# Two transformer layers on one core: score steps in twos and the four value steps of a pair as one group, in a new order of all units

## The diff under test

All times in the three tables are new, and so is the order of every engine's steps. `sm` has two times for its four steps instead of four, and `av` one for its four; a new table `TOGETHER` says how many steps share a time, and steps of one time follow each other in the list. The instructions of each step are the same. `True` is the first layer, `False` the second. Key times modulo 17.0 show where a step falls within the repeating pair.

```diff
 PAIR_TIMES = {
     True: {
...
-        "sm": (5.767, 7.05, 8.349, 10.212),
-        "max": (4.621, 6.113, 7.045, 11.909),
-        "exp": (6.789, 6.838, 8.233, 8.831, 9.42, 12.593, 12.594, 17.798),
+        "sm": (4.42, 13.507),
+        "max": (7.815, 8.69, 12.906, 13.558),
+        "exp": (8.013, 9.657, 9.968, 10.508, 14.009, 14.277, 14.405, 14.406),
...
-        "t": (21.872, 22.797, 23.753, 24.307, 24.345, 25.423, 25.845, 26.416),
-        "tc": (22.216, 23.711, 23.751, 23.918, 24.135, 26.097, 26.263, 26.676),
-        "av": (29.155, 29.319, 29.394, 29.967),
+        "t": (21.596, 21.625, 22.951, 22.955, 23.073, 23.306, 23.821, 25.724),
+        "tc": (20.232, 20.561, 20.697, 20.8, 22.226, 22.883, 23.163, 24.626),
+        "av": (28.985,),
...
     False: {
...
-        "sm": (5.049, 7.364, 13.191, 14.074),
-        "max": (5.893, 9.128, 15.173, 15.811),
-        "exp": (8.263, 9.732, 9.879, 11.582, 15.911, 15.998, 16.502, 18.275),
+        "sm": (0.378, 8.072),
+        "max": (-0.807, 2.009, 8.934, 9.65),
+        "exp": (1.997, 2.717, 5.719, 5.747, 12.298, 13.057, 13.515, 14.166),
...
-        "t": (22.578, 23.109, 23.645, 23.885, 25.104, 25.66, 28.406, 30.752),
-        "tc": (22.41, 23.168, 23.253, 24.784, 25.747, 26.58, 28.563, 32.084),
-        "av": (25.689, 26.112, 31.768, 32.784),
+        "t": (21.908, 22.231, 22.428, 22.925, 22.927, 23.222, 23.471, 24.877),
+        "tc": (20.561, 22.23, 22.312, 22.463, 22.543, 22.609, 23.566, 25.207),
+        "av": (31.813,),
...
+TOGETHER = {"sm": 2, "av": 4}
...
         for g in range(UNITS * PAIRS):
             for name, times in PAIR_TIMES[g < B * PAIRS].items():
+                n = TOGETHER.get(name, 1)
                 for i, t in enumerate(times):
-                    add(t + PERIOD * g, name, g, *([i] if len(times) > 1 else []))
+                    for j in range(n):
+                        add(t + PERIOD * g, name, g, *([n * i + j] if n * len(times) > 1 else []))
```

More of the change, by code:

```diff
@@ L108 @@
-        "t": (21.872, 22.797, 23.753, 24.307, 24.345, 25.423, 25.845, 26.416),
-        "tc": (22.216, 23.711, 23.751, 23.918, 24.135, 26.097, 26.263, 26.676),
-        "av": (29.155, 29.319, 29.394, 29.967),
-        "o": (32.178,),
+        "q": (-19.613,),
+        "rot_q": (-18.076,),
+        "hi_q": (-10.477,),
+        "lo_q": (-13.953,),
+        "k": (-9.811,),
+        "rot_k": (-8.703,),
+        "hi_k": (-3.82,),
+        "lo_k": (-3.782,),
+        "sm": (4.42, 13.507),
+        "max": (7.815, 8.69, 12.906, 13.558),
@@ L112 @@
+        "exp": (8.013, 9.657, 9.968, 10.508, 14.009, 14.277, 14.405, 14.406),
+        "recip": (21.517,),
+        "spread": (21.481,),
+        "r": (30.676,),
+        "rc": (30.38,),
+        "t": (21.596, 21.625, 22.951, 22.955, 23.073, 23.306, 23.821, 25.724),
+        "tc": (20.232, 20.561, 20.697, 20.8, 22.226, 22.883, 23.163, 24.626),
+        "av": (28.985,),
+        "o": (31.427,),
     },
     False: {
[L114 to L117, removed]
@@ L118 @@
-        "hi_k": (-1.163,),
-        "lo_k": (-1.085,),
-        "sm": (5.049, 7.364, 13.191, 14.074),
-        "max": (5.893, 9.128, 15.173, 15.811),
-        "exp": (8.263, 9.732, 9.879, 11.582, 15.911, 15.998, 16.502, 18.275),
[L123 to L126, removed]
-        "t": (22.578, 23.109, 23.645, 23.885, 25.104, 25.66, 28.406, 30.752),
-        "tc": (22.41, 23.168, 23.253, 24.784, 25.747, 26.58, 28.563, 32.084),
-        "av": (25.689, 26.112, 31.768, 32.784),
@@ L130 @@
-        "o": (37.864,),
+        "q": (-9.577,),
+        "hi_q": (-10.606,),
+        "lo_q": (-9.04,),
+        "k": (-5.151,),
+        "hi_k": (-4.568,),
+        "lo_k": (-5.058,),
+        "sm": (0.378, 8.072),
+        "max": (-0.807, 2.009, 8.934, 9.65),
+        "exp": (1.997, 2.717, 5.719, 5.747, 12.298, 13.057, 13.515, 14.166),
+        "recip": (13.973,),
+        "spread": (14.016,),
+        "r": (26.664,),
+        "rc": (26.783,),
+        "t": (21.908, 22.231, 22.428, 22.925, 22.927, 23.222, 23.471, 24.877),
@@ L131 @@
+        "tc": (20.561, 22.23, 22.312, 22.463, 22.543, 22.609, 23.566, 25.207),
+        "av": (31.813,),
+        "o": (31.107,),
     },
@@ L134 @@
     True: {
[L135 to L178, removed]
+        "norm0": (-40.892,),
+        "root0": (-36.45, -34.203, -33.574, -32.998),
+        "normalise0": (-27.618,),
+        "turn0": (-24.423,),
@@ new lines @@
+        "shift0": (-23.405,),
+        "high0": (-22.104,),
+        "low0": (-24.757,),
+        "v": (-14.195, -13.951, 0.134, 1.745, 17.497, 33.667, 48.169, 82.915),
+        "bias0": (17.871,),
+        "out": (154.059, 157.259, 157.267, 157.393),
+        "res0": (156.313,),
+        "norm1": (156.831,),
+        "root1": (156.97, 157.179, 158.446, 159.323),
+        "normalise1": (159.878,),
+        "bias1": (218.561,),
+        "turn1": (162.598,),
+        "shift1": (161.012,),
+        "high1": (161.219,),
@@ new lines @@
+        "low1": (160.954,),
+        "load": (142.779,),
+        "cq": (166.106, 166.402, 170.469, 178.22, 189.369, 198.61, 208.339, 209.135),
+        "rot_cq": (163.677, 164.04, 170.268, 179.649, 187.454, 196.084, 203.475, 205.764),
+        "cs": (171.296, 185.847, 204.455, 217.5),
+        "turn_c": (171.945, 187.117, 203.466, 213.873),
+        "cmax": (175.848, 187.567, 206.796, 215.075),
+        "csub": (170.766, 186.937, 205.335, 212.431),
+        "cexp": (182.933, 195.943, 213.45, 217.71),
@@ new lines @@
+        "csum": (181.866, 196.023, 213.239, 217.723),
+        "cnorm": (184.384, 201.302, 212.575, 213.856),
+        "turn_p": (194.841, 211.941, 218.392, 219.118),
+        "cout": (221.665, 222.227, 224.488, 224.931),
+        "res1": (223.964,),
+        "norm2": (224.01,),
+        "root2": (224.74, 225.776, 227.357, 227.376),
+        "normalise2": (228.844,),
+        "bias2": (254.605,),
+        "turn2": (233.585,),
+        "shift2": (231.671,),
+        "high2": (234.342,),
+        "low2": (231.884,),
@@ L179 @@
+        "gate": (236.784, 237.375, 250.834, 252.787),
+        "gelu": (236.381, 238.767, 251.107, 251.484),
+        "fout": (254.95, 255.282, 256.617, 256.973),
+        "res2": (256.858,),
     },
     False: {
[L181 to L223, removed]
+        "norm0": (-36.659,),
+        "root0": (-31.55, -28.628, -28.391, -23.74),
@@ new lines @@
+        "normalise0": (-22.132,),
+        "turn0": (-18.127,),
+        "shift0": (-19.306,),
+        "high0": (-19.079,),
+        "low0": (-13.219,),
+        "v": (14.213, 14.688, 28.093, 28.132, 52.784, 53.102, 79.323, 80.969),
+        "bias0": (92.502,),
+        "out": (153.5, 153.525, 156.232, 156.468),
+        "res0": (152.882,),
+        "norm1": (154.87,),
+        "root1": (156.566, 157.19, 157.401, 158.138),
+        "normalise1": (165.894,),
+        "bias1": (200.582,),
+        "turn1": (169.56,),
@@ new lines @@
+        "shift1": (168.858,),
+        "high1": (170.344,),
+        "low1": (162.882,),
+        "cs": (175.348, 181.448, 189.337, 189.887),
+        "turn_c": (174.83, 179.656, 188.571, 188.935),
+        "cmax": (177.802, 181.763, 190.582, 195.196),
+        "csub": (168.01, 168.365, 177.878, 190.292),
+        "cexp": (183.367, 188.523, 194.325, 198.129),
+        "csum": (183.633, 184.944, 196.482, 197.411),
+        "cnorm": (170.729, 175.473, 196.508, 197.378),
+        "turn_p": (188.151, 188.522, 198.352, 203.126),
@@ new lines @@
+        "cout": (200.63, 201.773, 206.409, 207.392),
+        "res1": (206.446,),
+        "norm2": (206.762,),
+        "root2": (208.122, 209.276, 209.292, 210.262),
+        "normalise2": (210.583,),
+        "bias2": (219.777,),
+        "turn2": (212.349,),
+        "shift2": (212.781,),
+        "high2": (216.854,),
+        "low2": (208.571,),
+        "gate": (218.992, 220.139, 220.492, 232.826),
+        "gelu": (220.571, 220.69, 222.134, 238.674),
+        "up": (220.113, 223.881, 224.969, 234.125),
@@ L224 @@
+        "hid": (216, 222.276, 222.527, 238.07),
+        "fout": (239.72, 240.723, 241.84, 241.919),
+        "res2": (242.686,),
     },
@@ L226 @@
 ONCE_TIMES = {
-    ("ada", 0): (-135.703,),
-    ("vecs", 0): (-38.502,),
+    ("ada", 0): (-530.193,),
+    ("vecs", 0): (-102.109,),
     ("whi",): (
-        -170.45, -115.08, -108.143, -99.113, -24.843, -23.245, -15.399, -0.08, 31.431, 450.087, 467.537, 485.052,
-        528.964, 554.804, 556.83, 613.961, 614.7),
+        -128.744, -74.091, -62.816, -26.702, -23.958, -14.715, -14.354, -4.314, 17.22, 443.558, 498.715, 501.786,
+        539.546, 542.556, 543.448, 611.413, 636.079),
     ("wlo",): (
-        -50.114, -18.362, -10.586, -9.605, -0.436, 0.373, 10.575, 17.723, 30.693, 471.542, 475.305, 530.379,
-        540.968, 584.696, 592.755, 656.263, 657.896),
@@ L235 @@
[L235 to L267, removed]
+        -103.887, -48.519, -25.33, -21.345, -19.59, 3.768, 4.982, 19.585, 23.602, 479.407, 510.393, 517.129,
+        539.352, 548.564, 584.04, 644.913, 735.417),
```

(33 more changed lines are left out.)

## What the kernel has to compute

```python
def attention(x, ctx, Wq, Wk, Wv, Wo, bo):          # 16 heads of 64
    q, k, v = heads(x @ Wq), heads(ctx @ Wk), heads(ctx @ Wv)
    # first layer only: q, k = rope(q), rope(k)
    a = softmax(einsum('bihd,bjhd->bhij', q, k) * 64 ** -0.5)
    return einsum('bhij,bjhd->bihd', a, v).reshape(...) @ Wo + bo

h = ada_ln(x, cond);  x = attention(h, h, ...) + x
h = ada_ln(x, cond);  x = attention(h, context, ...) + x
h = ada_ln(x, cond);  x = ff(h) + x                 # gelu; gated in the second layer
```

## Where the time went without the edit

| | |
|---|---|
| time, median of 3 runs | 1305.99 us (1301.68 to 1308.82) |
| the profiled execution's own time | 1308.69 us |
| its span | 1306.9 us |
| TensorE matmuls (PE) busy | 1191.7 us (91%) |
| ScalarE (ACT) busy | 887.9 us (68%) |
| VectorE (DVE) busy | 807.4 us (62%) |
| GpSimd (POOL) busy | 526.5 us (40%) |
| chain of work that ended last | PE 73%, DVE 12%, issue 5%, ACT 5%, POOL 3% |
| transposes of the probabilities, L984 | 289.8 us, 2048 |
| value matmuls, L1009 | 244.4 us, 1024 records |
| score matmuls, L973, three passes | 130.7, 103.6 and 103.1 us, 512 each |
| exponentials, L1212 | 353.4 us, 512 |
| copies of transposed probabilities, L1222 | 281.4 us, 512 |

### One profiled run, no edit

How to read it: one execution, slowest core, us unless ns; L and a number is a source line. 1 busy time by engine, 2 the same in 40 slices (tenths; PEclk the granted TensorE clock), 3 DMA queues, 4 the chain that set the end, 5 groups by cost and what they waited for, 6 DMA issues and landing times.

```text
span 1306.9 us, 20304 instructions
## 1 busy us (share of the span) xinstructions
PE 1191.7 (91%) x7102; PEld 762.6 (58%) x7102; DVE 807.4 (62%) x1595; ACT 887.9 (68%) x1971; POOL 526.5 (40%) x444
## 2 busy tenths in 40 slices
PE   5799998898988989888999899999999999999965
PEld 4466565465654556645556466665666666665644
DVE  4645747785477845777645865485648664674443
ACT  2577767469665687655976678679777878678711
POOL 2655546964469645596511721031013201221021
PEclk9799999999989999998999999999999999999976
DMA  5222000000000000000000002300000000000000
GB/s 182 77 76 72 21 1 25 1 2 9 2 9 1 1 1 9 9 16 3 1 25 10 25 9 46 69 1 9 9 1 1 9 9 1 1 2 1 9 1 9
DMA packets 37316, 24.80 MB, mean 19 GB/s; under 512 B 18656, under 2 KB 31328, under 8 KB 37216
## 3 DMA queue, kind: packets, MB, share of 16 engines
q1 hardware_dynamic: 36640, 22.45, 6.1%
q10 hardware_dynamic: 576, 1.05, 0.2%
HBM read 17.20 MB, written 6.29 MB: 18 GB/s over the span
## 4 chain that ended last, share of the span: by engine, by line
PE 73%; DVE 12%; issue 5%; ACT 5%; POOL 3%; DMA 1%; SPq 0%; DVEq 0%; POOLq 0%; ACTq 0%
PE pj_bank L984 16%; PE o_bank L1009 15%; PE s_pair L973 14%; PE pj_bank L852 5%; PE pj_bank L1021 5%; PE pj_bank L854 4%; PE pj_bank L853 4%; PE pj_bank L993 2%; PE pj_bank L1055 2%; DVE rot_b L1435 2%; PE pj_bank L1071 2%; DVE negmax L1447 2%; ACT arena L1212 1%; PE pj_bank L1035 1%; PE pj_bank L929 1%
## 5 line engine op out<-in xcount | busy, mean ns | idle before, releaser
L1447 DVE TENSOR_REDUCE negmax<-s_pair 128x2 f32<-128x1024 f32 x256 | 310.6, 1214 | 174.6 <-PE s_pair L973 174.2
L1222 ACT COPY arena<-pj_bank 128x512 f32<-128x512 f32 x512 | 281.4, 594 | 139.2 <-PE pj_bank L984 137.1
L1212 ACT ACTIVATE arena<-s_pair,negmax 128x512 f32<-128x512 f32 x512 | 353.4, 703 | 20.7 <-DVE negmax L1447 20.3
L984 PE MATMUL pj_bank<-ident,arena 128*128 128x128 f32 x2048 | 289.8, 283 | 9.0 <-ACT c_probsT L1258 3.8
L984 PEld LDWEIGHTS pj_bank<-ident,arena 128*128 128x128 f32 x2048 | 229.4, 143 | 92.1 <-issue 52.8
L1009 PE MATMUL o_bank<-arena,v_sb 128*64 128x512 f32 x1024 | 244.4, 607 | 0.0
L784 POOL TENSOR_TENSOR r_in<-recips,ones 128x512 f32<-128x512 f32 x64 | 66.9, 1046 | 411.6 <-DVE recips L1455 371.7
L762 POOL TENSOR_TENSOR rot_b<-rot_b,rope_cs 128x512 f32<-128x512 f32 x96 | 124.7, 1299 | 79.6 <-DVE rot_b L1435 79.6
L973 PE MATMUL s_pair<-k_hi,q_hi 64*128 64x512 f32 x512 | 130.7, 507 | 9.1 <-ACT arena L1212 8.7
L1009 PEld LDWEIGHTS o_bank<-arena,v_sb 128*64 128x64 f32 x1024 | 65.2, 137 | 115.3 <-issue 96.3
L1212 ACT ACTIVATION_READ_ACCUMULATOR arena<-s_pair,negmax 128x1 f32 x512 | 110.0, 215 | 0.0
(11 more groups left out here) (172 smaller groups left out, 1828.3 us busy)
## 6 DMA issues: line engine op xcount, KB each, us to landing
stage<-w SPq DMA_DIRECT2D x11, 256.0 KB, 2.9
vw_s<-x_new SPq DMA_DIRECT2D x8, 256.0 KB, 2.6
vw<-vw_s SPq DMA_DIRECT2D x32, 64.0 KB, 2.2
arena<-w ACTq DMA_DIRECT2D x4, 256.0 KB, 5.0
x_sb<-x SPq DMA_DIRECT2D x4, 256.0 KB, 3.5
cqT<-w SPq DMA_DIRECT2D x2, 512.0 KB, 8.6
wo<-w SPq DMA_DIRECT2D x2, 512.0 KB, 7.4
kw_s<-h_hi SPq DMA_DIRECT2D x4, 256.0 KB, 2.4
```

Of the source, the lines that this page charges most:

```text
L984: ins = pe.transpose(pj("t", g, i)[:, t * P:(t + 1) * P], probs[:, g % 2, t, head, kt * P:(kt + 1) * P], ident[:, :])
L1212: act.activation(probs[:, g % 2, t, head, :], scores("sm", g, t)[:, head, :], ACT.Exp, bias=negmax[:, g % 2, t, head:head + 1], accum_out= ...
L1222: act.copy(probsT[:, i // 2, i % 2, :], pj("t", g, i)).then_inc(S["pt_made"], 1)
L1447: dve.tensor_reduce(negmax[:, g % 2, t, :], scores("sm", g, t)[:, :, :], AX_X, ALU.max, negate=True).then_inc(S["max_made"], 1)
```

## Forecast, written ahead of the run

The prediction took TensorE to bound the kernel where the change acts, fully so in the second layer. Fewer passages save 51 us at most, waits take about half, leaving about 23 us: 1283 us, range 1256 to 1318 us.

## On the chip

The edit saved 5.1% of the run time.

The changed kernel takes 1238.58 us (median of 4 runs, 1237.86 to 1239.94) against 1305.1 us: 66.5 us less, ratio 0.9491 with a 95% interval of 0.9463 to 0.9519. The profiled execution's span is 1236.1 us against 1306.9 us, 70.8 us less; TensorE's busy time fell by 50.9 us (1191.7 to 1140.8) and its idle time by 19.9 us (115.2 to 95.3).

A forecast was written before the change was run, and what follows sets the result against it.

The forecast's parts named there:

- TensorE bounds the second layer, and less than fully the first: Both layers: TensorE is busy 134.56 of 136 us at full clock in the second, 122.37 of 136 in the first.
- passages between differently shaped matmuls: Score, value and transpose groups on TensorE: each interruption removed saves about 0.32 us, 20 + 31 = 51 us at most.
- the forecast's count: Second layer: joined score and value steps remove up to 3 interruptions a pair, over 32 pairs.
- the sum: Second layer: up to 3 x 0.32 us a pair over 32 pairs, 31 us of the 51 us at most.
- New waits take back half the gain: TensorE, mostly first layer: waits for exponentials and ScalarE's copies cost about half the gain, leaving about 23 us.
- Bunching is a risk that could end at 1332 us: Bunched copies and exponentials hold TensorE up 1.2 us in each of 64 pairs, 77 us; slower by over 0.5%: 0.21.

## Review

### Why the prediction was wrong: the first layer's waits fell instead of rising

The forecast was 1283 us, 23 us faster, and the measured gain is 66.5 us. The direction came as forecast, but most of the gain came from a source that the forecast did not have. The main cause is the new order in the first layer, which took away most of TensorE's waits and the stretches at half clock that came with them: of the 70.8 us by which the profiled span shrank, three first-layer units make 58.3 us. A first-layer unit (one sample's pass through the layer) went from 167.7 to 146.6 us, with TensorE's idle time in it from 16.1 to 6.7 us and its granted clock from 0.94 to 0.99. With the first layer's score steps set apart again in the changed kernel, and nothing else altered, the kernel took 1247.6 us: the grouping there is worth about 9 us in all, and the unit, at 148.3 us, keeps 19.4 of its 21.1 us.

Point by point:

- *TensorE bounds the second layer, and less than fully the first.* Right: 1.5 us of idle time in a second-layer unit against 16.1 us in a first-layer one. But the conclusion was drawn the wrong way round: the layer with the idle time was the one with something to gain from an order.
- *The gain is in passages between differently shaped matmuls, 0.32 us for each interruption removed, 20 us in the first layer and 31 us in the second.* The cost is real, but the term is too large, and it is not the main one. In the first layer, 64 interruptions put back cost about 9 us of time, 0.14 us each. In TensorE's work they cost more: one unit with its 16 interruptions back was busy for 2.6 us longer, at full clock, while the changed unit had about 3 us at half clock, an excess of some 1.5 us; at equal clock that makes 4.1 us, 0.26 us each (an estimate). In the second layer, at full clock before and after, busy time fell by 4.7 us in the unit looked at for the 24 interruptions of the forecast's count, 0.19 us each, and waits gave 2.5 us back: the transposes, no longer broken by score steps, stop for ScalarE's copies. So the whole change gave 8.2 us over three second-layer units, 2.7 us a unit where the sum had 7.7 us.
- *New waits take back half the gain, most of them in the first layer.* **This is the step that failed.** The forecast weighed only what bunched scores and transposes do to the order, and took the first layer's old waits as given, although the change moves all units. Those waits were the price of the old order: 5.7 us in a unit for normalised rows, 3.3 us for a bank that cross-attention held and 2.2 us for a gelu. All three are gone from the unit looked at. That the waits for normalised rows held the old kernel up was shown by cutting its norms short (three Newton rounds left out of two norms in each first-layer unit): no order was changed, and it took 23.7 us less. The same cut in the changed kernel gave 3.7 us.
- *The clock was left out.* After most of its longer waits in the first layer TensorE ran on at half clock. In the kernel before, one second norm reads so on TensorE's timeline:

```profile
373.37 0.39 PE L854 MATMUL pj_bank<-v_w_lo,h_hi 128*128 128x512 f32 x1
376.50 1.12 PE L929 MATMUL pj_bank<-ident,h_f 128*128 128x128 f32 x4 [2.74 <-DVE h_f L1402]
377.40 1.06 PE L984 MATMUL pj_bank<-ident,arena 128*128 128x128 f32 x4
...
378.99 0.63 PE L973 MATMUL s_pair<-k_hi,q_lo 64*128 64x512 f32 x2
```

and in single microseconds (stretch, busy us of the engines, PEclk):

```profile
374.00:375.00 1.00, 0.00 (x0) 0.00 (x0) 0.83 (x6) 0.38 (x1) 0.10 (x1) 1.00 0.00 0
375.00:376.00 1.00, 0.00 (x0) 0.00 (x0) 0.93 (x5) 0.00 (x0) 0.00 (x0) 0.77 0.64 193
376.00:377.00 1.00, 0.51 (x3) 0.51 (x4) 1.00 (x3) 0.00 (x0) 0.00 (x0) 0.50 0.24 70
...
381.00:382.00 1.00, 1.00 (x6) 1.00 (x5) 0.31 (x1) 0.60 (x2) 0.00 (x0) 0.50 0.00 0
382.00:383.00 1.00, 1.00 (x5) 0.55 (x6) 0.07 (x1) 1.00 (x2) 0.00 (x0) 0.81 0.00 0
```

  The engine stands for 2.74 us, the clock falls to 1.2 GHz within the wait, and the next 6 us of work run at that clock. The same unit has three more stretches at half clock, from about 423, 461 and 488 us, each in or right behind a wait: 3.3 us for the bank, 1.4 us for a score buffer and 2.2 us for the gelu; its second wait for normalised rows, 2.9 us, has none. In the changed unit the one stretch follows the new wait for a rotation, 2.3 us. In the kernel with the short norms, 5.0 us of waits less made a first-layer unit 7.4 us shorter; 3.3 us of that is busy time, with the clock at 0.97 instead of 0.94.

- *Bunching is a risk that could end at 1332 us.* The mechanism is real, though the change mostly avoids it: the same groups put into the old order, with nothing else moved, took 1447.1 us, with 61.4 us of score steps waiting for exponentials.

What stays open: the first layer's unit steps and its pair steps were not separated. Most of the new unit steps with the old pairs took 1422.1 us, so they do not work without pairs that fit them; the new pairs with the old unit steps were not tried. Nor was the second layer's grouping priced by itself: setting its groups apart in the new order made a unit 21.8 us longer, 12.8 us of it idle time, as the row maxima and what follows them then seem to come late. The waits for the bank and for the gelu, and the clock, are read from the traces, and were not tried one by one. The cut norms also take some work off VectorE, so that their 23.7 us is not the price of the waits alone.

### What to carry to other kernels

Where one list orders all engines, read the idle time of the bounding engine stage by stage before weighing a new order: the waits found there, and the work at half clock behind them, are what an order can give back. A cost saved per instruction counts at its full size only where no wait follows it; grouping the scores was worth about 9 us in the first layer of one order, while grouping scores and value steps in both layers of another cost 142 us. A step of a tuned order that is moved by itself tells little of the change that moved all of them, so price a wait by shortening what it waits for, with the order left alone.

### What the runs showed of the hardware

Part of the old wait for the norms came from VectorE's tiny instructions, some of which lasted until a GpSimd instruction that was running had ended. VectorE in the kernel before, just ahead of the wait shown above:

```profile
368.34 1.25 DVE L74 TENSOR_SCALAR half_var<-var_eps 128x4 f32<-128x4 f32 x1
...
371.67 1.20 DVE L82 TENSOR_TENSOR sq<-sq,half_var 128x4 f32<-128x4 f32 x1
372.91 1.20 DVE L84 SCALAR_TENSOR_TENSOR rstd<-sq,rstd 128x4 f32<-128x4 f32 x1
374.15 0.16 DVE L80 TENSOR_TENSOR sq<-rstd 128x4 f32<-128x4 f32 x1
```

GpSimd at the same time:

```profile
368.28 1.29 POOL L764 TENSOR_TENSOR rot_a<-rot_a,rot_b 128x512 f32<-128x512 f32 x1
...
371.58 1.28 POOL L793 TENSOR_TENSOR q_lo<-rot_a,q_hi 128x512 fp32r<-128x512 f32 x1
372.81 1.29 POOL L753 TENSOR_TENSOR x_res<-x_sb,bias_rows 128x512 f32<-128x512 f32 x1
```

Each of the first three instructions of 4 elements a partition ends when GpSimd's does (369.59 and 369.57 us, 372.87 and 372.86 us, 374.11 and 374.10 us), and takes 1.20 to 1.25 us; the next one, with GpSimd idle, takes 0.16 us. In the first-layer unit before, nine such instructions took over 0.3 us, 8.5 us more in all than at 0.16 us each; in that of the changed kernel four did, 2.8 us more. The Trainium skill, page "SBUF — State Buffer", section "Who interferes with whom", says that VectorE instructions with two inputs in SBUF, or in a mode that uses both its ports, and GpSimd's block each other for the whole of an instruction; these rows agree, for instructions as short as 0.16 us.

Passing between shapes of matmul has a cost: 16 score groups more in a first-layer unit came with 2.6 us more of busy time (142.52 against 139.94 us), 0.16 us for each, although the granted clock was 1.00 instead of 0.99; at equal clock the estimate is 0.26 us. The Trainium skill, page "TensorEngine Tiling (Array Packing)", section "Key Properties", says that a change of the tiling mode drains the engine; the rows bear out a cost at such a change, and do not show whether draining is what it consists of.
